# One gather in 48 moved from GpSimd to single-row SyncE transfers, and one penalty transfer per chunk

**Profiler page.** How to read it: one execution, slowest core, us unless ns; L and a number is a source line. 1 busy time by engine, 2 the same in 40 slices (tenths; PEclk the granted TensorE clock), 3 DMA queues, 4 the chain that set the end, 5 groups by cost and what they waited for, 6 DMA issues and landing times. The chain is left out here.

```text
span 5062.4 us, 85961 instructions
## 1 busy us (share of the span) xinstructions
PE 4220.3 (83%) x20459; PEld 3127.3 (62%) x20459; DVE 4382.2 (87%) x11710; ACT 2808.4 (55%) x7582; POOL 3206.2 (63%) x3329
## 2 busy tenths in 40 slices
PE   8877877787776676657999999999999999998998
PEld 3455656565444444434677777777777777776666
DVE  5898888889989887666599999999999999998665
ACT  4875555555544444001577777777777776773222
POOL 2067777777777777777377777777777777770000
PEclk9999999999889989778999999999999999999999
DMA  6234444443333333435777777777777777773000
GB/s 204 75 106 134 136 136 137 139 134 112 104 104 103 102 104 104 132 105 177 223 202 215 215 216 215 215 216 215 216 216 215 216 216 215 216 216 98 7 15 29
DMA packets 312381, 778.97 MB, mean 154 GB/s; under 512 B 75107, under 2 KB 131681, under 8 KB 311889
## 3 DMA queue, kind: packets, MB, share of 16 engines
q0 software_dynamic: 212592, 654.04, 44.3%
q1 hardware_dynamic: 95665, 116.48, 7.3%
q10 hardware_dynamic: 3632, 2.88, 0.2%
HBM read 691.52 MB, written 81.59 MB: 153 GB/s over the span
## 5 line engine op out<-in xcount | busy, mean ns | idle before, releaser
L875 POOL DMA_INDIRECT big<-xt_table,big x1617 | 1573.7, 973 | 741.0 <-issue 455.5
L1886 POOL DMA_INDIRECT big<-kv_table,walk_s x1664 | 1577.3, 948 | 533.1 <-issue 490.8
L1083 PE MATMUL pb<-big,walk_s 128*128 128x256 f32 x3234 | 1088.6, 433 | 313.4 <-DMA big<-xt_table,big 241.5
L910 ACT ACTIVATE walk_s<-walk_s,big 128x128 f16<-128x128 f16 x3136 | 983.5, 401 | 459.9 <-DVE walk_s L1233 459.7
L1312 DVE TENSOR_TENSOR node_a<-node_a,pb 128x256 f32 (+1 forms) x1617 | 675.2, 418 | 323.4 <-PE pb L1083 303.6
L1925 PE MATMUL pb<-big,early 128*128 128x264 f32 x3328 | 835.2, 394 | 98.7 <-issue 82.2
L1083 PEld LDWEIGHTS pb<-big,walk_s 128*128 128x128 f32 x3234 | 568.4, 213 | 433.0 <-DMA big<-xt_table,big 300.8
L1909 PE MATMUL pb<-node_a,late 128*128 x3328 | 810.4, 386 | 1.4 <-issue 0.7
L1925 PEld LDWEIGHTS pb<-big,early 128*128 128x128 f32 x3328 | 604.6, 190 | 216.1 <-issue 117.8
L993 PE MATMUL pb<-walk_s 128*128 128x256 f16 x1568 | 453.4, 292 | 290.9 <-ACT walk_s L910 268.8
L1909 PEld LDWEIGHTS pb<-node_a,late 128*128 128x128 f32 x3328 | 600.7, 190 | 66.6 <-issue 2.0
(11 more groups left out here) (314 smaller groups left out, 5595.1 us busy)
## 6 DMA issues: line engine op xcount, KB each, us to landing
xt_table<-big SPq DMA_DIRECT2D x98, 512.0 KB
big<-kv_table,walk_s POOLq DMA_INDIRECT x1664, 3.7
big<-xt_table,big POOLq DMA_INDIRECT x1617
late<-pen_table SPq DMA_DIRECT2D x832, 12.1 KB
kv_table<-big SPq DMA_DIRECT2D x49, 256.0 KB, 3.9
x_store<-big SPq DMA_DIRECT2D x49, 128.0 KB, 3.9
big<-x_store SPq DMA_DIRECT2D x6, 1024.0 KB, 11.9
out<-big SPq DMA_DIRECT2D x48, 128.0 KB
```

What stands on the lines that cost most here:

```text
L875: e.indirect_dma_start(sum_rows[:, q % SUM_ROWS, k, :], None, rows_of, bass.IndirectOffsetOnAxis(ap=idx_all[:, i:i + 1], axis=0))\
L910: ins = e.activation(hot_v[:, t % SORT_HOTS, v, :], hot_q[:, t // FOUR % FOURS, :, t % FOUR], ACT.Copy, scale=part_c[:, t:t + 1])
L1083: e.matmul(pb[:, bank, 0:D], one_hot, sum_rows[:, q % SUM_ROWS, k, :], start=True, stop=True)\
L1886: e.indirect_dma_start(rows[:, q % ROW_RING, k, 0:2 * D], None, kv_table, bass.IndirectOffsetOnAxis(ap=src_i[:, i:i + 1], axis=0))\
```

**Timings so far.**

| what | value |
|---|---|
| time, median of 3 runs | 5064.68 us (5063.49 to 5070.65) |
| profiled execution, its own time | 5064.16 us |
| its span | 5062.4 us |
| gathers of the attention stage, GpSimd L1886 | 1664, busy 1577.3 us, mean 948 ns |
| VectorE busy from 3300 to 4000 us | 684.43 of 700 us |
| GpSimd busy from 3300 to 4000 us | 529.68 of 700 us |
| TensorE busy from 3300 to 4000 us, granted clock | 641.13 of 700 us, 1.00 |
| mean busy share of the DMA engines there | 0.74 |

**Task.**

```python
K, V, Q = (h @ Wk), (h @ Wv), (h @ Wq)          # 6250 nodes, 8 heads x 32
score = einsum('ehd,ehd->eh', K[src], Q[dst]) / sqrt(HD) + edge_bias
m = segment_max(score, dst)
ex = exp(score - m[dst])
attn = ex / segment_sum(ex, dst)[dst]
out = segment_sum(attn[:, :, None] * V[src], dst) @ Wp + bp
```

**Modification.** SyncE fetches the 128 rows of every 48th item (30 items, the last item of quads 12, 24, ...) by 128 transfers of one row each, whose row numbers it reads into registers from a list in SBUF. They go from `kv_table` to a buffer in DRAM, and a last transfer brings the buffer into the ring. The 128 are spread over three chunks, behind the table transfers of each. GpSimd skips these items. The penalties of a chunk come in one transfer in place of 8.

```diff
+FAR_CHUNKS, FAR_ITEMS, FAR_REGS, FAR_RING = 3, 30, 32, 6
+        far_step = FAR_CHUNKS * CHQ
+        def far_quad(m):
+            return (m + 1) * far_step
+        def far_item(m):
+            return far_quad(m) * QUAD + QUAD - 1
...
+        def far_begin(e, m):
+            if m % FAR_RING == 0:
+                e.dma_start(far_row, far_list[m:m + FAR_RING, :].rearrange("(a m) p -> a (m p)", a=1)).then_inc(s_wq, 16)
+                e.wait_ge(s_wq, 48 + 16 * (2 + m // FAR_RING))
+        def far_part(e, regs, m, part):
+            lo, hi = (-(-P * k // FAR_CHUNKS) for k in (part, part + 1))
+            for p in range(lo, hi):
+                if p % FAR_REGS == 0:
+                    e.reg_load(regs, far_row[0:1, m % FAR_RING * P + p:m % FAR_RING * P + p + FAR_REGS])
+                row = e.snap(regs[p % FAR_REGS], min_val=0, max_val=NP_ - 1)
+                e.dma_start(far_rows[m * P + p:m * P + p + 1, :], kv_table[bass.ds(row, 1), :])\
+                    .then_inc(s_far[m % 2], 16)
+        def far_end(e, m):
+            q = far_quad(m)
+            e.wait_ge(s_far[m % 2], s_far0[m % 2] + 16 * P * (m // 2 + 1))
+            x_sum.free(e, 2 * q + 1, 2 * ROW_RING)
+            e.dma_start(rows[:, q % ROW_RING, QUAD - 1, 0:2 * D], far_rows[m * P:(m + 1) * P, :]).then_inc(s_xin[0], 16)
...
         def x_tables(e):
...
-                for h in range(HEADS):
-                    e.dma_start(pens[h::HEADS, g % 2, :], pen_table[g * CH:(g + 1) * CH, :]).then_inc(x_tab[g % 2], 16)
+                e.dma_start(pens[:, g % 2, :],
+                            pen_table[g * CH:(g + 1) * CH, :].unsqueeze(1).to_broadcast([CH, HEADS, PENS]))\
+                    .then_inc(x_tab[g % 2], 16)
...
+                if g == 0:
+                    far_lists(e)
+                m, part = divmod(g, FAR_CHUNKS)
+                if m < FAR_ITEMS:
+                    if part == 0:
+                        far_begin(e, m)
+                    far_part(e, regs, m, part)
+                    if part == FAR_CHUNKS - 1:
+                        far_end(e, m)
...
         def x_gather(e):
...
+                    if far_of(i) is not None:
+                        continue
                     e.indirect_dma_start(rows[:, q % ROW_RING, k, 0:2 * D], None, kv_table,
```

More of the change, by code:

```diff
@@ L167, in build @@
         carry_table = dram("carry_table", (CHUNKS, 4 * SPAN))
+        far_list = dram("far_list", (FAR_ITEMS, P), I32)
+        far_rows = dram("far_rows", (FAR_ITEMS * P, 2 * D))
         node_a = sb("node_a", (W + 1) * AW)
@@ L1840, in late_queries, with far_of @@
             return range(FIRST_Q + n * LATE_Q, min(FIRST_Q + (n + 1) * LATE_Q, W)) if n < LATE_QS else ()
+        far_step = FAR_CHUNKS * CHQ
[3 more added lines that the diff above has]
+            return far_quad(m) * QUAD + QUAD - 1
+        def far_of(i):
+            m, r = divmod(i - far_item(0), far_step * QUAD)
+            return m if r == 0 and 0 <= m < FAR_ITEMS else None
+        assert far_step % ROW_RING == 0 and far_quad(FAR_ITEMS - 1) < QUADS and table.shape[1] >= 2 * QUADS + FAR_RING * P
@@ new lines, in build, with far_lists @@
+        far_row = table[0:1, 2 * QUADS:2 * QUADS + FAR_RING * P]
+        s_far, s_far0 = (s_uin, s_xlast), (32, 16)
+        def far_lists(e):
+            e.wait_ge(s_recc, 3 * WALK_G)
+            i = far_item(0)
+            e.dma_start(far_list.rearrange("m p -> p m"),
+                        src_i[:, i:i + (FAR_ITEMS - 1) * far_step * QUAD + 1:far_step * QUAD],
+                        allow_slow_non_contiguous=True).then_inc(s_wq, 16)
+            e.wait_ge(s_wq, 48 + 16)
+        def far_begin(e, m):
+            if m % FAR_RING == 0:
+                e.dma_start(far_row, far_list[m:m + FAR_RING, :].rearrange("(a m) p -> a (m p)", a=1)).then_inc(s_wq, 16)
+                e.wait_ge(s_wq, 48 + 16 * (2 + m // FAR_RING))
@@ new lines, in far_end, with rows_landed @@
+        def far_end(e, m):
[3 more added lines that the diff above has]
+            e.dma_start(rows[:, q % ROW_RING, QUAD - 1, 0:2 * D], far_rows[m * P:(m + 1) * P, :]).then_inc(s_xin[0], 16)
+        far_loads = sum(k % FIRST_LOADS == 0 for k in range(len(x_loads) - 1))
+        def rows_landed(e, q):
+            far = min((q + 1 - far_quad(0) + far_step - 1) // far_step, FAR_ITEMS) if q >= far_quad(0) else 0
+            if q % ROW_RING == far_quad(0) % ROW_RING:
+                e.wait_ge(s_kv[q % ROW_RING], 16 * (QUAD * (q // ROW_RING + 1) - far))
+            else:
+                e.wait_ge(s_kv[q % ROW_RING], 16 * QUAD * (q // ROW_RING + 1))
+            if far_of(q * QUAD + QUAD - 1) is not None:
+                e.wait_ge(s_xin[0], 16 * (far_loads + far))
@@ L1842, in x_tables @@
         def x_tables(e):
+            regs = [e.alloc_register(f"far{k}") for k in range(FAR_REGS)]
             e.wait_ge(s_penst, 32)
@@ L1872, in tables_in @@
         def tables_in(e, g):
-            e.wait_ge(x_tab[g % 2], 16 * (HEADS + 1) * (g // 2 + 1))
+            e.wait_ge(x_tab[g % 2], 32 * (g // 2 + 1))
         def x_gather(e):
@@ L2058, in multiply @@
                 x_q.done(e, q)
-                e.wait_ge(s_kv[q % ROW_RING], 16 * QUAD * (q // ROW_RING + 1))
+                rows_landed(e, q)
                 keys = rows[:, q % ROW_RING, :, 0:D].rearrange("p (b k) n -> p b k n", b=2)
```

**Predicted.** The prediction took GpSimd and VectorE as nearly balanced in the attention stage, with SyncE's new work just fitting 59.5 us per item. Removing VectorE's gather waits gave about -5 us, or 5059 us, range 5044 to 5130.

**Effect.** Slower: a run takes 26.4% more time than it did.

| | before | after |
|---|---|---|
| time, median of 8 runs | 5065.72 us (5059.93 to 5071.22) | 6403.1 us (6396.93 to 6413.53) |
| ratio, 95% interval | | 1.2642 [1.2629, 1.2656] |
| span of the profiled execution | 5062.4 us | 6401.4 us |
| VectorE busy in the span | 4382.2 us | 4386.1 us |

The change costs 1337 us, 44.6 us for each of the 30 items, and VectorE has no more to do. The page of the changed kernel, its parts 1 and 2 (busy time by engine, then tenths in 40 slices), shows where the time lies: the attention stage is now full of holes, and TensorE's granted clock falls in them.

The account below looks back on a forecast made before the run.

Parts of the forecast that it names:

- a row at 0.4 us with its register work: SyncE's queue: estimated cost of one single-row transfer including register work, 0.4 us, so 128 rows are 51 us.
- a one-row transfer of 0.23 us: SyncE's queue in the kernel before: a measured one-row transfer, 0.23 us, used to estimate the new row's cost.
- a small table load of 0.47 us: SyncE's queue in the kernel before: the small carries load, 0.47 us, used to estimate the new row's cost.
- an item at 58 us that just fits: SyncE: 51 us of rows, tables (3 x 1.1 us) and two landings (about 4 us), against 59.5 us available.
- The way to a slower kernel that the forecast named: SyncE: at 0.47 us a row an item needs 67 us, making 5300 us; chance of slower by over 0.2%: 0.35.
- the forecast's picture of a SyncE that keeps up: SyncE in the attention stage: each item lands some 7 us before VectorE wants it, tables 30 us ahead.
- the relief of GpSimd: GpSimd's gathers: 30 fewer free 37.5 us, little on the path; VectorE's 4.6 us waits go almost wholly, about -5 us.
- VectorE's 6.5 us of waits for picked queries: VectorE in the attention stage: these waits, 6.5 us, are not touched, or by a little.
- The penalties: SyncE's eight transfers: 4.9 us falls to perhaps 0.6 us, giving nothing by itself because SyncE idles there.

**Why the prediction was wrong.**

**The main cause.** The changed kernel is slower, 6403.1 against 5065.72 us, because SyncE can't issue the 128 single-row transfers of an item (128 edges) in the time that VectorE takes for three chunks (48 items). It needs 104.4 us for an item, VectorE 59.5 us, and 30 x 44.9 = 1347 us is the measured 1337 us to within 1%. VectorE stands still for 1283 us in 30 waits for these rows. Four kernels that change only what SyncE issues or where it goes follow the same line, to within 4%:

| what SyncE issues for an item | item | 30 x (item - 59.5) | measured over before |
|---|---|---|---|
| 128 rows to DRAM, register addresses (the change) | 104.4 us | 1347 us | 1337 us |
| the same, 509 of 512 values, one piece | 112.5 us | 1590 us | 1570 us |
| the same, fixed addresses | 88.2 us | 861 us | 837 us |
| 128 rows to SBUF, register addresses | 70.1 us | 318 us | 307 us |
| 64 rows to DRAM, register addresses | 59.4 us, with time left | none | 15 us less |

The distance between items would give the time whatever held the items up, so the table alone doesn't name the cause. That it is the number and the kind of SyncE's instructions follows from the changes themselves: the landings and waits of an item were kept in each of these kernels, its time moved with the instructions alone, and with 64 rows VectorE's waits for the rows vanished. So a fixed latency of each item is ruled out.

**Contention with the gathers is not the cause.** While VectorE waits for SyncE, the gathers stop too, and the row's issue stays as it was: its median is its minimum, 0.492 us, over all 3840. The core's 16 DMA engines are near idle in those stretches (0.02 to 0.03 of their time from 4040 to 4060 us), and 12 to 16 rows were issued in 10 us there as well as beside running gathers. On the Trainium skill's page Perfetto Trace Analysis, the section "What "DMA-bound" means" names such a bound, the issuing engine's sequencer, and says that its track is then solid with DMA slices that stand for making descriptors, not for moving data; by that rule, the queue's rows agree, with 31 to 33 us of transfers behind 1.1 us of tables, chunk after chunk; of each 0.683 us in them the transfer's issue is 0.492 us and the rest register work.

**The step that failed.** The forecast put a row at 0.4 us with its register work, between a one-row transfer of 0.23 us and a small table load of 0.47 us, and from that an item at 58 us that just fits. A row cost (104.4 - 5) / 128 = 0.78 us, its share of the register loads included. Three parts were missed or sized too small:

- The transfer of 0.23 us in the kernel before brings 64 edge numbers into SBUF. This one goes to DRAM, and its issue takes 0.492 us; with the destination in SBUF it took 0.225 us, in DRAM 0.579 us in the same kernel. The row of before was of another kind than the thing that it stood for.
- The register instructions take 0.19 us from row to row. The forecast gave them no size of their own: its 0.4 us for a row held them and the transfer together, and the transfer alone took more than that.
- The load of 32 registers takes 2.12 us, four for each item, 8.5 us. It had no term of its own in the sum.

Taking the register work away gave less than its 0.19 us a row, since the transfer then grew from 0.492 to 0.589 us: with nothing between them, 42 transfers to DRAM took 26.43 us, one every 0.63 us. Why they grew stays open. That the 16 pieces of a row cost time was a guess, made after the result, that fell. On the Trainium skill's page DMA: Bandwidth & Descriptors, the section "Why a DMA increments its semaphore by 16 and not by 1" explains that a transfer is split over as many engines, up to 16, as divide its slowest dimension; the 512 values went as 16 packets of 128 B, as the trace of this case records them, and 509 as one, and the one was slower, 0.556 us.

**What was right.** The way to a slower kernel that the forecast named, SyncE over its 59.5 us so that the last row comes late, is what happened; it was given 67 us for an item and 5300 us where 104.4 us and 6403 us came. The law behind it was right and its input was not, and the forecast's range ended at 5130 us, below the 5300 us of this rival of its own. With half the rows the forecast's picture of a SyncE that keeps up came true, at 5058.96 us beside 5073.56 us for the kernel before in the runs with it; that this is the forecast's own figure, 5059 us, is chance.

**The gain was sized too small.** The forecast took the relief of GpSimd as worth 5 us: the 4.6 us for which VectorE waits for gathered rows. It held that VectorE's 6.5 us of waits for picked queries (TensorE's matmuls) would hardly change. With the single rows left out and GpSimd relieved of the same 30 gathers, the kernel took 5052.04 us beside 5073.56 us, some 21 us less (ratio 0.9959 [0.9945, 0.9974]), and both waits were gone: from 2600 to 4560 us VectorE waited 0.7 us in all, and 12.6 us before. The penalties have no part in it (ratio 1.0001 when changed alone), as forecast. The multiply of the keys, over the stage, in the kernel before and in the one with the relief alone (shortest, median and longest in ns, first and last start in us):

```profile
L2061 DVE TENSOR_TENSOR big<-big,pb x416: 1200/1215/1223, 2481.0 to 4570.8; 128x1024 f32<-128x1024 f32 x139
L2130 DVE TENSOR_TENSOR big<-big,pb x416: 1200/1214/1222, 2483.8 to 4558.2; 128x1024 f32<-128x1024 f32 x139
```

From the first to the last it is 2089.8 us before and 2074.4 us with the relief, 15.4 us less, and 17.9 us less than the 2092.3 us of the kernel in which only the penalties changed. So the waits themselves, 11.9 us, are most of what the stage gained. The two whole spans differ by less, 11.5 us (5062.4 and 5050.9 us), than the medians, 21.5 us: the profile of before belongs to the runs with a median of 5065.72 us, and the same kernel took 5073.56 us in the runs beside this experiment. What makes those 8 us stays open.

A wait for a gather costs more than its own length, since waits for TensorE follow it. In the kernel before, one wait of 1.0 us lies between 3740 and 3770 us, and the two distances between table loads around it are 21.01 and 21.55 us in place of 19.83, some 2.9 us together; VectorE's waits in the 30 us are the 1.0 us for the gather, before 3744.16, and then 1.6 us for TensorE, up to 3755.62. The windows of the kernel before there (busy time and instructions of PE, PEld, DVE, ACT, POOL, then granted clock):

```profile
3740.00:3750.00 10.00, 8.11 (x46) 6.52 (x45) 8.86 (x15) 6.05 (x14) 7.56 (x9) 0.99 0.74 214
3750.00:3760.00 10.00, 9.96 (x46) 7.93 (x46) 8.30 (x14) 7.49 (x19) 7.56 (x9) 0.83 0.76 216
```

and those of the kernel with the relief alone:

```profile
3740.00:3750.00 10.00, 9.22 (x51) 7.54 (x51) 9.86 (x16) 7.35 (x21) 7.33 (x9) 1.00 0.75 220
3750.00:3760.00 10.00, 9.15 (x52) 7.30 (x50) 9.71 (x16) 7.09 (x17) 7.56 (x9) 1.00 0.71 204
```

TensorE first ran less (8.11 us busy), and in the next 10 us its mean granted clock is 0.83: part of that time at the lower of its levels, 1.2 GHz. It is busy throughout there and gets 46 matmuls done where the other kernel has 52, and VectorE goes short. The same order stands at a second place: a wait of 1.34 us for a gather before 4265.11, a mean granted clock of 0.91 from 4265 to 4285 us, and a wait of 1.44 us for TensorE before 4276.56. The two places hold 3.0 of the 7.8 us for which VectorE waited for TensorE; that a gather stands behind the rest too is argued, not tested.

**A cost that nobody priced.** Writing the list of row numbers, 3840 single words of 4 B, goes through the DMA engines just as the first gathers start. From 2480 to 2500 us a gather took a median of 9.5 us to land in the changed kernel and 3.7 us in the one without the list, and VectorE's first multiply of the keys came at 2501.4 us and not at 2483.8 us. It may be why the kernel with half the rows is 7 us slower than the one with none. No run took the list away alone.

**What to carry to other kernels.**

Price work for a queue by an instruction of the same kind, with the same destination, shape and address, and count the register instructions and register loads around it; a factor of two in a term that is multiplied by 128 and stands against a bound turns "just fits" into the bottleneck. A stream of transfers from one engine has a capacity, here one row in 0.68 us and four register loads of 2.12 us for 128 rows, and below it a stage loses nothing while above it every microsecond of excess is lost. Where two engines are balanced to one per cent, the waits that one has for the other don't give the whole price of the imbalance: waits for a third engine can hang on them, and a short stall can be followed by a stretch at a lower granted clock.

**What the runs showed of the hardware that was not expected.**

- The issue of a 2 KB transfer on SyncE's queue took 0.225 us from DRAM into SBUF and 0.492 to 0.589 us from DRAM to DRAM. Cut in 16 pieces or in one made no gain: 0.492 us in 16 pieces, 0.556 us in one, both with register addresses.
- With fixed addresses and nothing between them, the DRAM-to-DRAM transfers took longer each (0.589 us) than with register work between them (0.492 us).
- A load of 32 registers from SBUF took SyncE 2.12 us (median of 120).
- One transfer of 128 penalty rows took 0.52 us to issue, where eight of 16 rows took 4.9 us together; here the number of transfers counted, not that of the rows.
